# Column halves of 512 instead of 460 beside a direct block of 152, and the first tile's expert products placed between two products

**Trace summary.** One profiled execution on the slowest core, in us unless ns is written; L12 is line 12 of the kernel. 1 busy time (PEld: TensorE's weight loads), 2 busy tenths in 40 slices (PEclk: granted clock), 3 DMA queues, 4 the chain that ended last, 5 costly groups with the idle time before them and its releaser, 6 DMA issues.

```text
span 347.4 us, 5817 instructions
## 1 busy us (share of the span) xinstructions
PE 342.5 (99%) x1941; PEld 314.6 (91%) x1941; DVE 248.7 (72%) x638; ACT 101.3 (29%) x234; POOL 18.1 (5%) x37
## 2 busy tenths in 40 slices
PE   8999999999999999999999999999999999999996
PEld 7999999999999999998899899899899899889985
DVE  4772399976286799678688777867857957868743
ACT  5661452322222750431212313204123023121200
POOL 3000000010003000101001001001001000100000
PEclk9999999999999999999999999999999999999999
DMA  7961311111010165463054045026116306305103
GB/s 215 346 231 60 86 40 60 62 68 39 22 60 2 60 162 192 146 249 122 26 208 161 0 181 215 0 104 234 57 32 242 121 26 248 122 24 192 53 0 121
DMA packets 17327, 39.87 MB, mean 115 GB/s; under 512 B 2595, under 2 KB 8995, under 8 KB 17316
## 3 DMA queue, kind: packets, MB, share of 16 engines
q1 hardware_dynamic: 17172, 39.66, 32.7%
q10 hardware_dynamic: 144, 0.07, 0.1%
HBM read 29.92 MB, written 10.63 MB: 117 GB/s over the span
## 4 chain that ended last, share of the span: by engine, by line
PE 98%; DVE 1%; issue 0%
PE ps L888 40%; PE ps L841 22%; PE ps L878 13%; PE ps L829 11%; PE ps L904 7%; PE ps L898 3%; PE ps L810 1%; PE ps L924 1%; DVE o_sb L797 0%; PE ps L855 0%; PE ps L912 0%; DVE warm L584 0%
## 5 line engine op out<-in xcount | busy, mean ns | idle before, releaser
L841 PE MATMUL ps<-wf,wc_hl 128*128 128x460 f32 (+1 forms) x432 | 76.4, 338 | 0.0
L841 PEld LDWEIGHTS ps<-wf,wc_hl 128*128 128x128 f32 x432 | 70.2, 188 | 5.9
L888 PE MATMUL ps<-g_pair,xs 128*128 128x460 f32 x288 | 67.2, 372 | 0.0
L888 PEld LDWEIGHTS ps<-g_pair,xs 128*128 128x128 f32 x288 | 52.4, 188 | 5.5
L878 PE MATMUL ps<-gd,xs 128*128 128x256 f32 x384 | 47.8, 282 | 0.0
L878 PEld LDWEIGHTS ps<-gd,xs 128*128 128x128 f32 x384 | 47.2, 188 | 0.3
L888 PE MATMUL ps<-g_pair,xs_s 128*128 128x460 f32 x192 | 44.9, 371 | 0.0
L797 DVE TENSOR_TENSOR o_sb<-ps,o_sb 128x460 f32<-128x460 f32 (+1 forms) x48 | 23.8, 514 | 22.2 <-PE ps L904 21.8
L829 PE MATMUL ps<-wf,wc_hl 128*128 128x460 f32 (+1 forms) x216 | 38.9, 343 | 0.0
L888 PEld LDWEIGHTS ps<-g_pair,xs_s 128*128 128x128 f32 x192 | 35.5, 188 | 3.8
L829 PEld LDWEIGHTS ps<-wf,wc_hl 128*128 128x128 f32 x216 | 35.8, 193 | 3.3 <-ACT wf L284 0.3
(11 more groups left out here) (90 smaller groups left out, 327.6 us busy)
## 6 DMA issues: line engine op xcount, KB each, us to landing
x_raw<-xT SPq DMA_DIRECT2D x16, 512.0 KB, 3.4
o_sb<-xr SPq DMA_DIRECT2D x16, 512.0 KB, 3.9
out<-o_sb SPq DMA_DIRECT2D x14, 512.0 KB, 2.7
wf_raw<-wf SPq DMA_DIRECT2D x6, 580.0 KB, 6.2
wc_raw<-wc SPq DMA_DIRECT2D x5, 512.0 KB, 3.3
c_st<-p_dram SPq DMA_DIRECT2D x21, 72.5 KB, 2.2
p_dram<-p_hl SPq DMA_DIRECT2D x2, 580.0 KB, 9.1
wf_raw<-wc SPq DMA_DIRECT2D x8, 128.0 KB, 3.5
```

Source lines behind the costliest of these rows:

```text
L841: ins = pe.matmul(ps[NB * odd + b][:, 0:width(b)], wc_hl[odd][:, a, k * P:(k + 1) * P], wfb[b][:, m, k, :], start=(k == 0 and i == 0), sto ...
L888: ins = pe.matmul(half_sums(bank), tokens(kind, a)[:, j * P:(j + 1) * P], operand(weight, j, m), start=(start and j == 0 and n == 0), stop ...
```

**Timings so far.**

- median of 3 runs: 349.11 us (348.9 to 349.62)
- profiled execution: 349.22 us, span of its core 347.4 us
- PE busy: 342.5 us (99%), 1941 matmuls
- PEld (weight loads) busy: 314.6 us (91%), 1941
- DVE busy: 248.7 us (72%)
- ACT busy: 101.3 us (29%)
- POOL busy: 18.1 us (5%)
- chain that ended last: PE 98%, DVE 1%

**Reference program.**

```python
# x (8, 256, 1024); one adapter id per batch; 8 experts of rank 16, two chosen per token
base  = x @ weight.T + bias                                   # conditioning layer
y     = base + scale[id] * ((x @ lora_a[id].T) @ lora_b[id].T)
logits = y @ gate_w.T                                         # (..., 8)
w_full = one_hot(top2(logits)) weighted by softmax of the two
low    = y @ lora_A.T                                         # 8 experts x 16 ranks
out    = x + y @ base_w.T + base_b + 2.0 * sum_e w_full[e] * (low[e] @ lora_B[e].T)
```

**Modification.** The halves become 512 columns wide (460 before), and the direct block 136 (240 before), or 152 with the adapter's 16 ranks in front (256 before). The direct block then holds only the expert ranks and the gate; all 1024 outputs lie in the two halves, so each tile has two output pieces in place of three, and the 104-column expert products are gone. The direct matmuls no longer stand ahead of the products: each of the first four products has one direct matmul in front of each of its own, alternating. In the first stage the direct block's matmuls alternate with those of the block beside it. The order of the products becomes A11, S3, S2, S1, A12, then A22 and S4; the expert products of tile 0's first half stand between the product with A12 and the one with A22. ScalarE and VectorE form the token sums in a new order, partly at the end of the batch before, and the buffers are laid out anew (left out here).

```diff
-HALF = 460
+HALF = 512
 DIRECT = W - 2 * HALF
 BLOCKS = [(0, DIRECT), (DIRECT, DIRECT + HALF), (DIRECT + HALF, W)]
 GD = R + DIRECT
 LORA = slice(R, R + ER)
 GATE = slice(R + ER, R + EG)
-OUTS = [(0, DIRECT - EG), (DIRECT - EG, DIRECT - EG + HALF), (DIRECT - EG + HALF, D)]
+OUTS = [(0, HALF), (HALF, D)]
...
-A11, A12, A21, A22, S2, S3, S4 = range(7)
-S1 = A21
+A11, A12, A21, A22, S3, S1, S2, S4 = range(8)
...
-FINALS = 6
+FINALS = 4
 SUMS = 4
+ACCS = 6
...
-                token_stack_high(b, 0)
-                sum_high(b, S3, raw_s3, 2)
+                if first:
+                    sum_high(b, S3, raw_s3, 1)
+                    sum_high(b, S1, raw_s1, 2)
                 sum_high(b, S2, raw_s2, 3)
-                stack_copy(b, 0)
-                token_stack_high(b, 1)
-                sum_high(b, S4, raw_s4, 4)
-                sum_high(b, S1, raw_s1, 4)
-                stack_copy(b, 1)
                 act.wait_ge(s_prod, PRODS * b + 1)
                 act.activation(u1[:], half_sums(BANK_A), ACT.Copy).then_inc(s_u1, 1)
+                sum_high(b, S4, raw_s4, 4)
+                if first:
+                    for kind in (T1, T4):
+                        for j in (2, 3):
+                            difference_high(kind, j)
+                token_stack_high(b, 0)
+                stack_copy(b, 0)
+                if not last:
+                    act.wait_ge(s_x[0], 16 * b + 32)
+                    x_quadrant_high(A11, raw_a11)
                 gate_exp(b, 0)
-                gate_exp(b, 1)
-                weighted_high(b, 0)
-                weighted_high(b, 1)
+                if not last:
+                    act.wait_ge(s_x[1], 16 * b + 32)
+                    act.wait_ge(s_prod, PRODS * b + 3)
+                    x_quadrant_high(A21, raw_a21)
                 if first:
                     act.wait_ge(s_lbr, 16)
+                    act.wait_ge(s_pst, 32)
+                    act.wait_ge(s_c, 16 * len(STACK_P))
                     split_high(act, lbf_hl[:, HI, :], lbf_raw[:]).then_inc(s_lbh, 1)
+                token_stack_high(b, 1)
+                weighted_high(b, 0)
+                stack_copy(b, 1)
                 if not last:
-                    for n, (kind, raw) in enumerate(QUADRANTS):
-                        if n % 2 == 0:
-                            act.wait_ge(s_x[n // 2], 16 * b + 32)
-                        act.wait_ge(s_prod, PRODS * b + (1, 5, 5, 6)[n])
-                        x_quadrant_high(kind, raw)
-            act.wait_ge(s_tl, 4 * HT)
+                    act.wait_ge(s_prod, PRODS * b + 5)
+                    x_quadrant_high(A12, raw_a12)
+                gate_exp(b, 1)
+                if not last:
+                    act.wait_ge(s_prod, PRODS * b + 6)
+                    x_quadrant_high(A22, raw_a22)
+                weighted_high(b, 1)
+                if not last:
+                    sum_high(b + 1, S3, raw_s3, 1)
+                    sum_high(b + 1, S1, raw_s1, 2)
...
+            def form_s3(b):
+                dve.tensor_tensor(raw_s3, raw_a11, raw_a21, ALU.subtract).then_inc(s_sf, 1)
+            def form_s1(b):
+                dve.wait_ge(s_sf, SUMS * b + 1)
+                dve.tensor_tensor(raw_s1, raw_a21, raw_a22, ALU.add).then_inc(s_sf, 1)
...
+            finals = [(o[0][0], half_sums(BANK_A)), (o[0][1], half_sums(BANK_D)),
+                      (o[1][0], half_sums(BANK_C)), (o[1][1], half_sums(BANK_B))]
+            def final(b, n):
+                slot, sums = finals[n]
+                dve.wait_ge(s_out, FINALS * b + n + 1)
+                dve.tensor_tensor(slot, sums, slot, ALU.add).then_inc(s_free, 1)
             def batch(b, first=False, last=False):
-                dve.wait_ge(s_xlo, XPARTS * b + 4)
-                if first:
-                    token_stack_low(b, 0)
-                dve.tensor_tensor(raw_s1, raw_a21, raw_a22, ALU.add).then_inc(s_sf, 1)
-                dve.wait_ge(s_sf, SUMS * b + 1)
-                dve.tensor_tensor(raw_s3, raw_a11, raw_a21, ALU.subtract).then_inc(s_sf, 1)
+                x_low(b, 4, S3, raw_s3)
                 dve.wait_ge(s_sf, SUMS * b + 2)
-                dve.tensor_tensor(raw_s2, raw_s1, raw_a11, ALU.subtract).then_inc(s_sf, 1)
+                dve.tensor_tensor(raw_s2, raw_a22, raw_s3, ALU.subtract).then_inc(s_sf, 1)
+                x_low(b, 6, S2, raw_s2)
                 dve.wait_ge(s_sf, SUMS * b + 3)
                 dve.tensor_tensor(raw_s4, raw_a12, raw_s2, ALU.subtract).then_inc(s_sf, 1)
-                if not first:
-                    token_stack_low(b, 0)
-                x_low(b, 4, S3, raw_s3)
-                x_low(b, 5, S2, raw_s2)
-                token_stack_low(b, 1)
-                x_low(b, 6, S4, raw_s4)
-                x_low(b, 7, S1, raw_s1)
-                routing(b, 0)
-                routing(b, 1)
+                x_low(b, 5, S1, raw_s1)
+                x_low(b, 7, S4, raw_s4)
+                if first:
+                    late_differences(13, (T1, T4))
+                token_stack_low(b, 0)
                 dve.wait_ge(s_u1, b + 1)
                 for h in range(2):
                     dve.wait_ge(s_o[h], 16 * b + 16)
-                dve.tensor_tensor(o[1][2], o[1][2], u1[:], ALU.add).then_inc(s_acc, 1)
+                dve.tensor_tensor(o[1][1], o[1][1], u1[:], ALU.add).then_inc(s_acc, 1)
                 dve.wait_ge(s_prod, PRODS * b + 2)
+                dve.wait_ge(s_acc, ACCS * b + 1)
+                dve.tensor_tensor(o[1][1], half_sums(BANK_C), o[1][1], ALU.add).then_inc(s_acc, 1)
+                dve.wait_ge(s_prod, PRODS * b + 3)
                 dve.tensor_tensor(u2[:], half_sums(BANK_B), u1[:], ALU.add).then_inc(s_acc, 1)
-                dve.wait_ge(s_prod, PRODS * b + 3)
-                dve.wait_ge(s_acc, 6 * b + 1)
-                dve.tensor_tensor(o[1][2], half_sums(BANK_C), o[1][2], ALU.add).then_inc(s_acc, 1)
+                routing(b, 0)
+                token_stack_low(b, 1)
+                dve.wait_ge(s_acc, ACCS * b + 3)
+                dve.tensor_tensor(o[0][1], o[0][1], u2[:], ALU.add).then_inc(s_acc, 1)
+                dve.tensor_tensor(o[1][0], o[1][0], u2[:], ALU.add).then_inc(s_acc, 1)
+                dve.wait_ge(s_prod, PRODS * b + 4)
+                dve.tensor_tensor(o[1][1], half_sums(BANK_D), o[1][1], ALU.add).then_inc(s_acc, 1)
                 weighted_low(b, 0)
-                dve.wait_ge(s_acc, 6 * b + 2)
-                dve.tensor_tensor(o[0][2], o[0][2], u2[:], ALU.add).then_inc(s_acc, 1)
-                dve.tensor_tensor(o[1][1], o[1][1], u2[:], ALU.add).then_inc(s_acc, 1)
-                dve.wait_ge(s_prod, PRODS * b + 4)
-                dve.wait_ge(s_acc, 6 * b + 3)
-                dve.tensor_tensor(o[1][2], half_sums(BANK_D), o[1][2], ALU.add).then_inc(s_acc, 1)
-                weighted_low(b, 1)
                 if first:
                     dve.wait_ge(s_lbh, 1)
                     split_low(dve, lbf_hl[:, LO, :], lbf_raw[:], lbf_hl[:, HI, :]).then_inc(s_lbl, 1)
+                routing(b, 1)
                 if not last:
-                    for n, (kind, raw) in enumerate(QUADRANTS):
-                        x_low(b + 1, n, kind, raw)
-                dve.wait_ge(s_acc, 6 * b + 6)
-                finals = [(o[0][0], ps[D_BANK[0]][:, R + EG:GD]), (o[0][1], half_sums(BANK_A)),
-                          (o[0][2], half_sums(BANK_D)), (o[1][0], ps[D_BANK[1]][:, R + EG:GD]),
-                          (o[1][1], half_sums(BANK_C)), (o[1][2], half_sums(BANK_B))]
-                for n, (slot, sums) in enumerate(finals):
-                    dve.wait_ge(s_out, FINALS * b + n + 1)
-                    dve.tensor_tensor(slot, sums, slot, ALU.add).then_inc(s_free, 1)
-            dve.wait_ge(s_const, 3)
+                    for n in range(2):
+                        x_low(b + 1, n, *QUADRANTS[n])
+                final(b, 0)
+                weighted_low(b, 1)
+                if not last:
+                    for n in range(2, 4):
+                        x_low(b + 1, n, *QUADRANTS[n])
+                    dve.wait_ge(s_xlo, XPARTS * b + XPARTS + 4)
+                    form_s3(b + 1)
+                    form_s1(b + 1)
+                dve.wait_ge(s_acc, ACCS * b + ACCS)
+                for n in range(1, FINALS):
+                    final(b, n)
...
-            early = range(EARLY)
+            def early_matmul(n, b, k, i, a, m):
+                stationary = wc_hl[0][:, a, k * P:(k + 1) * P] if n == 2 else wc0_hl[:, n, a, k, :]
+                start = k == 0 and i == 0 and not (n == 2 and b == 0)
+                return pe.matmul(block_sums(n, b), stationary, wfb[b][:, m, k, :], start=start,
+                                 stop=(k == KT - 1 and i == 2), skip_group_check=(b == 0))
             for k in range(KT):
-                if k < KT - 1:
-                    order = [(b, early) for b in range(NB)]
+                if k == 0:
+                    order = [((b,), range(EARLY)) for b in range(NB)]
```

(192 more changed lines are left out.)

10 lines of the change are left out of this document (3 added, 7 removed).

**Estimate beforehand.** TensorE, at full clock, was taken to bound the kernel everywhere. 349.1 us before plus 17.2 us (batches +8.7, first stage +8.5) and a little for waits gave 367 us, range 360 to 373; chance of slower 0.89.

**Outcome.** The edit cost 10.0% of the run time.

The changed kernel takes 384.31 us (median of 6 runs, 382.01 to 385.98) against 349.15 us before, 1.0998 times as long (95% interval 1.0947 to 1.1048). The forecast was 367 us, with 373 us as its upper end. The profiled execution took 385.98 us, its span 384.2 us against 347.4 us.

A forecast was written before the change was run, and what follows sets the result against it.

The forecast's parts named there:

- TensorE bounds the time everywhere, so issue intervals count: Whole kernel: TensorE is busy for all 27.70 us of a middle batch, so the issue interval of its matmuls counts.
- A 512-column matmul takes 0.231 us: Wide matmuls: at 0.44 ns a column, 512 columns take about 0.231 us, 0.023 more than 460.
- A short matmul has a floor of 0.107 us, beside a long one too: Direct matmuls of 152 columns and first-stage blocks of 136: each still costs 0.107 us, not its columns.
- Columns cost 17.2 us: Eight batches and first stage: net +1.1 us a batch, +8.7 us in all, and +8.5 us in the first stage.
- The other side, 344 us, if the short matmul's weight load hides in its long neighbour: Direct matmul takes 0.073 us, first stage stays as it is, time about 344 us; chance of faster 0.08.
- VectorE's new order seems to meet each deadline; 0 to 5 us of new waits: VectorE, busy 20.66 of 27.70 us, seems in time, tile 0's weighted low part close; 0 to 5 us allowed.
- The clock, granted in full: Middle batch: TensorE's clock is granted in full; no time was set down for a slower clock.

**Why the prediction was wrong.**

The measured loss, 35.2 us by the medians and 36.7 us between the two profiled spans, has two causes of nearly equal size. About 19 us is the price of the columns in a program in which TensorE has no free time: 512-column matmuls go at 0.227 to 0.232 us where 460-column ones took 0.21, and the narrower blocks beside them give almost nothing back. About 17.5 us is TensorE standing still or running at half clock: three pauses that each occur once (1.8, 4.4 and 4.0 us above the normal interval), a half-clock stretch of 3.41 us behind each, which costs 1.7 us, and a first rise of the clock to full speed that came 4.7 us later in the profiled execution and cost some 2.2 us. That the change made this rise late is not shown: in the profiles of three variants with the same opening it came at 4.3 to 5.9 us, and at 5.9 us before the change. With these three pauses taken out (one of 1.6 us stayed in the first batch), and the same columns, the kernel took 371.2 instead of 384.3 us, 1.0615 times the time before (95% interval 1.058 to 1.065). That lies within the range forecast, 360 to 373 us.

- *TensorE bounds the time everywhere, so issue intervals count.* Right for the steady part: TensorE is busy for all of a middle batch. (The 27.70 us that the forecast calls a middle batch are a stretch of one; from start to start it took 27.89, and 29.17 after the change. The sum does not use the figure.)
- *A 512-column matmul takes 0.231 us.* Right: 0.227 to 0.232 us where it follows one of its kind.
- *A short matmul has a floor of 0.107 us, beside a long one too.* Right for the widths tried, 76 and 152 columns, and shown in two ways. Twelve direct matmuls of 152 columns in a row, ahead of the twelve of 512, took 1.30 us, 0.108 each. With half of the direct matmuls' columns left out a middle batch stayed at 29.18 us (29.17 with all), and a short and a long matmul together at 0.34 us. It goes with the weight load: in the bias products, whose weights have 97 columns in place of 128, a matmul of 136 columns cost some 0.085 us. The Trainium skill, in TensorE: Matmul & The Clock Gate, section LDWEIGHTS (loading the stationary operand), puts a weight load at its number of columns over 1.2 GHz, by which 0.107 us is the estimate for 128 columns; the 0.108 us measured here agrees.
- *Columns cost 17.2 us.* Nearly: 19.2 us. The first stage came to 8.9 us for 8.5 forecast, the batches to 10.5 for 8.7. A batch grew from 27.89 to 29.17 us, by 1.29 instead of 1.08; 0.17 of the difference of 0.21 is that a direct matmul and its long neighbour take 0.3415 us together and not 0.338, 48 times; the rest was not followed up.
- *The other side, 344 us, if the short matmul's weight load hides in its long neighbour.* It does not: the long one behind a short one takes 0.27 us, 0.04 more than alone.
- *VectorE's new order seems to meet each deadline; 0 to 5 us of new waits.* This is the step that failed: the pauses measured 10.2 us, 15.3 with the half clock behind them. It looked at a middle batch, where it holds, and not at what runs once. It also looked at VectorE alone: of the three waits one was held by GpSimd, one by ScalarE's program order, and one by VectorE.
  - *The bias.* Two blocks of the last row tile ran paired, so they ended together. GpSimd needs 3.9 us for the bias parts and could start only then, because their place in memory is a weight buffer in use until then; before, it worked while the second block ran. With this one row tile computed block by block, and the buffer moved, the kernel took 377.3 us.
  - *The first batch.* ScalarE's list has the high parts of the next batch's tokens, and in this batch a 1.0 us split of the experts' matrix, ahead of the second tile's token stack. In the first batch the load of those tokens is issued only after a store of 9.3 us, so TensorE waited 3.9 us for a copy and a subtraction of 0.3 us together. With the order changed in this batch alone the kernel took 378.4 us; by the profiles 3.9 us of that fall are the edit's, as a wait of 1.6 us took the place of the old one, and the rest is that the clock fell once less and rose earlier.
  - *The fourth row tile.* The last early tiles' blocks ended in pairs as well, and 3.3 us of VectorE's evacuations, which begin only when a block has ended, stood between them and the fourth row tile. With the old order there the pause and its half clock were gone from the profile, 1.8 us each; the median fell by 2.0 us, to 382.4, and its interval overlaps that of the changed kernel.
- *The clock, granted in full.* The prediction had no term for it. After every one of the three pauses of the changed kernel's profile the granted clock fell to 0.50, the 1.2 GHz level, for 3.41 us, at a cost of 1.7 us a time. The Trainium skill, in TensorE: Matmul & The Clock Gate, section HAM oscillation — how this bites in real kernels, tells of work that restarts at the slow clock after a wait; this trace agrees but for the moment, as the clock fell 0.6 to 1.2 us after the work had begun again.

**What to carry to other kernels.**

Where TensorE is never idle, price a new tile width by its issue interval and put a floor under every short matmul (here 0.108 us, with weights of 128 columns); moving columns from short matmuls to long ones then costs the long ones in full. A change of order must be walked through the passages that run once (prologue, first iteration, the hand-over between stages), for each engine's in-order list, with buffers that share memory in mind: here a steady loop without one pause hid 10 us of pauses around it. Pairing two blocks delays the end of the first to the end of both, and everything that ran under the second comes to light; and a pause of TensorE can cost time at half clock on top of itself, here 1.7 us each.

**What the runs showed of the hardware that was not expected.**

- A pause of 1.7 us ahead of the fourth row tile was followed by 3.41 us at half clock in three of the five profiles that had it, and by none in the other two, with the same instructions. A pause of 1.6 us in the first batch was followed by none in both profiles that had it. The pauses of 3.3 to 4.6 us went with half clock every time, twice for 6.8 us in place of 3.41.
- The clock's first rise came at 4.3 to 11.1 us in the profiles of the changed kernel and its variants. Runs of the changed kernel spread over 4 us (382.0 to 386.0), those of the kernel before over 0.7 us. The two at 382.0 have a mean granted clock of 0.991, the other four 0.985 to 0.987.
- A matmul of 76 columns costs as much as one of 152 when a 512-column one follows: its own record shortens from 0.07 to 0.04 us, and its successor lengthens from 0.27 to 0.30 us. The cost of a short matmul is to be read from the pair, which takes 0.34 us in both cases.
